# The first attention block and its feed-forward computed as single fp32 products

**Trace summary.** The page is one execution under the profiler, slowest core; times in us unless marked ns, Lnnn a source line. Parts: engine busy times, 40 slices in busy tenths (PEclk is TensorE's granted clock), DMA queues, the critical chain, the costliest instruction groups (busy, mean ns, idle before and its releaser), DMA issues.

```text
span 126.6 us, 2782 instructions; the slowest of 8 cores (125.6 to 126.6 us)
## 1 busy us (share of the span) xinstructions
PE 98.2 (78%) x985; PEld 75.8 (60%) x985; DVE 103.4 (82%) x331; ACT 79.3 (63%) x178; POOL 16.4 (13%) x42
## 2 busy tenths in 40 slices
PE   0072880659599999999997877979888978788992
PEld 0041540527399999999765767969764436354581
DVE  3576779988799999996677889999888995767981
ACT  4248749275589866492389799998373571373550
POOL 6242002002220000000300000000012002204900
PEclk9999999999999999999999999999999999999999
DMA  2799999999500000000000000000000000000001
GB/s 89 118 279 280 305 321 320 316 335 320 214 0 0 0 5 0 0 0 8 0 0 0 5 0 5 0 5 0 0 5 3 0 0 0 3 0 0 5 0 41
DMA packets 3281, 9.44 MB, mean 75 GB/s; under 512 B 500, under 2 KB 1268, under 8 KB 3268
## 3 DMA queue, kind: packets, MB, share of 16 engines
q1 hardware_dynamic: 3268, 9.26, 24.2%
HBM read 9.13 MB, written 0.13 MB: 73 GB/s over the span
## 4 chain that ended last, share of the span: by engine, by line
PE 49%; DVE 30%; issue 7%; ACT 7%; DMA 3%; POOL 1%; SPq 0%; DVEq 0%; ACTq 0%
PE bank L1334 9%; PE bank L1191 6%; PE bank L1193 5%; PE bank L1192 5%; PE bank L1205 5%; DVE experts L1079 3%; DVE experts L1083 3%; PE bank L1344 3%; DMA ctx_turned<-ctx_turned_dram 3%; PE bank L1371 2%; PE bank L1215 2%; PE bank L1399 2%; DVE weights_lo L911 2%; PE bank L1355 2%; DVE stats L768 2%
## 5 line engine op out<-in xcount | busy, mean ns | idle before, releaser
L656 ACT ACTIVATE hidden<-bank,vectors 128x256 f32<-128x256 f32 x32 | 12.3, 484 | 5.9 <-PE bank L1193 5.9
L1205 PE MATMUL bank<-identity,normed 128*128 128x128 f32 x14 | 4.2, 343 | 11.3 <-DVE normed L901 10.9
L1334 PE MATMUL bank<-experts,hidden 128*128 128x128 f32 x96 | 12.4, 278 | 0.0
L1334 PEld LDWEIGHTS bank<-experts,hidden 128*128 128x128 f32 x96 | 11.7, 192 | 0.1
L550 POOL TENSOR_TENSOR tail_rstd<-tail_var_eps,minus_half 128x2 f32<-128x2 f32 x6 | 4.1, 696 | 49.7 <-DVE tail_var_eps L872 49.7
L1205 PEld LDWEIGHTS bank<-identity,normed 128*128 128x128 f32 x14 | 2.1, 151 | 13.6 <-issue 6.5
L1083 DVE TENSOR_TENSOR experts<-experts 128x1024 f16<-128x1024 f32 (+1 forms) x9 | 9.7, 1100 | 0.6 <-ACT experts L687 0.6
L1215 PE MATMUL bank<-zeros 128*128 128x512 f16 x37 | 9.5, 379 | 0.3 <-DVE fp_hidden L803 0.3
L1191 PE MATMUL bank<-qT_hi,experts_in_hi 128*128 128x256 f16 x32 | 8.7, 273 | 0.7 <-DVE qT_lo L760 0.7
L680 ACT ACTIVATE experts<-bank 128x512 f32<-128x512 f32 x16 | 8.7, 602 | 0.3 <-PE bank L1371 0.2
L1193 PE MATMUL bank<-qT_lo,experts_in_hi 128*128 128x256 f16 x32 | 8.7, 273 | 0.0
(11 more groups left out here) (278 smaller groups left out, 315.3 us busy)
## 6 DMA issues: line engine op xcount, KB each, us to landing
experts<-experts_dram SPq DMA_DIRECT2D x8, 512.0 KB, 13.3
weights_stage<-weights_dram SPq DMA_DIRECT2D x3, 512.0 KB, 8.6
weights_stage<-weights_dram SPq DMA_DIRECT2D x1, 832.0 KB, 20.4
weights_stage<-weights_dram SPq DMA_DIRECT2D x1, 640.0 KB, 18.8
fp_weight_rows<-fp_rows_dram SPq DMA_DIRECT2D x1, 576.0 KB, 18.2
weights_stage<-weights_dram SPq DMA_DIRECT2D x1, 424.0 KB, 5.8
weights_stage<-weights_dram SPq DMA_DIRECT2D x1, 196.0 KB, 19.0
bias_rows<-bias_rows_dram SPq DMA_DIRECT2D x1, 131.2 KB
```

Of the source, the lines that this page charges most:

```text
L656: z = a.activation(HF[:, k % NH, i * T:(i + 1) * T], b[:, i * T:(i + 1) * T], ACT.Gelu, bias=VEC[:, m:m + 1], scale=1.0)
L1205: i = nc.tensor.transpose(b[0:rows, n * P:(n + 1) * P], src, IDENT[:, :])
L1334: mm(col(b, j), HF[:, u, h:h + P], w2(k, m), start=m == 0, stop=False)
```

**Old kernel.**

| what | before |
|---|---|
| time, median of 3 runs | 128.29 us (128.19 to 128.38) |
| the profiled execution's own time | 128.37 us |
| its span, slowest core (all cores 125.6 to 126.6 us) | 126.6 us |
| granted TensorE clock, all cores | 0.998 to 1.0 |
| TensorE busy | 98.2 us (78%) |
| VectorE busy | 103.4 us (82%) |
| ScalarE busy | 79.3 us (63%) |
| GpSimd busy | 16.4 us (13%) |
| chain that ended last | TensorE 49%, VectorE 30%, ScalarE 7%, issue 7%, DMA 3% |

**Task.**

```python
# first attention, q = layernorm(x)
attn = leaky_relu(ctx @ q.T, 0.1)                       # 256 x 256, fp32
attn = attn / (sqrt(sum(attn * attn, axis=queries) + 1e-8) + 1e-8)
a = softmax(attn.T * 9, axis=context)
w = a @ ctx
h, g = tanh([q, w] @ W_lin + b_lin), sigmoid([q, w] @ W_gate + b_gate)
x = x + tanh(g_xattn[0]) * (q * g + h * (1 - g))
# first feed-forward, z = layernorm(x)
logits = z @ gate_w.T + gate_b                          # top 2 of 8 lora experts
x = x + tanh(g_ffn[0]) * (z @ weight.T + bias + 2 * lora(z, top2(logits)))
# layer 1: decayed recurrence, 8 experts 128 -> 512 -> 128 with gelu, top 2
# layer 2: attention with 16 heads, fp4-quantized feed-forward
# layer 3: attention (k = ctx @ Wk + bk, v = ctx @ Wv + bv), 8 experts and a shared one
```

**Modification.** The first attention and the first feed-forward read fp32 operands whole, in one product each instead of three, and so do the keys and values of the fourth attention; the casts and low halves that served them are left out, and so are the splits of their weights. The second tile's sum of squares moves from ScalarE to VectorE, where the epsilon is the start value of the reduction; for the first tile it is an extra column whose square is 1e-8. The combination is rewritten with a part that needs no gates taken out ahead, and done tile by tile. The mixing product goes over the context tiles in its outer loop. Bias rows are loaded ahead of the first weights, and the steps of the head stand in another order.

```diff
+ROOT_EPS0 = 1e-4
...
+SPLIT_FROM = {"L0x": "L1g", "L3k": "L3r"}
 PIECES = []
 for _l, (_a, _z) in enumerate(LOADS):
-    _c, _end = AT[_a][0], min(AT[_z][0] + AT[_z][1], SPLIT_COLS)
+    _c, _end = AT[SPLIT_FROM.get(_a, _a)][0], min(AT[_z][0] + AT[_z][1], SPLIT_COLS)
...
-    o = [("norm", "a0"), ("ctx_turned", 0), ("norm_end", "a0"), ("scan", 0)] + turn("a0") + [("ctx_one", 0), ("scores0", 0), ("rec_turned", 0)]
-    o += [("norm", "c")] + both("leaky") + both("square0") + [("piece", 0), ("piece_low", 0), ("exp_scale", 0)]
-    o += [("gates_x", 0), ("bias", 0), ("bias_low", 0)] + both("exp0") + both("mix0") + [("gates_bias", 0), ("norm_end", "c")]
-    o += [("gate_tanh", 0), ("rec", 0), ("piece", 1), ("piece", 2), ("piece", 3)] + both("weigh0")
-    o += both("turn_w0") + both("gates0") + [("turn_c", 0), ("bias_low", 1), ("piece_low", 1)]
-
-    o += both("combine0") + [("norm", "f0"), ("piece", 4)] + [("w1", e) for e in range(EARLY_EXPERTS)] + [("piece_low", 2), ("w1_low", 0), ("norm_end", "f0"), ("piece_low", 3)] + turn("f0")
-    o += [("turn_c_low", 0), ("logits0", 0), ("base_x", 0), ("route", "0"), ("piece", 5), ("w1", EARLY_EXPERTS), ("lora_scale", 0), ("w1_low", 1)] + both("lora") + both("base0") + [("gelu_table", 0)]
+    o = [("norm", "a0"), ("ctx_turned", 0), ("norm_end", "a0")] + turn("a0") + [("gate_tanh", 0), ("norm", "c"), ("scan", 0), ("scores0", 0), ("rec_turned", 0)]
+    o += both("leaky") + both("square0") + [("bias", 0), ("exp_scale", 0), ("gates_x", 0)] + both("exp0") + [("query_part", 0), ("bias_low", 0)]
+    o += both("mix0") + [("gates_bias", 0), ("norm_end", "c"), ("rec", 0), ("bias", 1)] + both("weigh0") + both("turn_w0") + [("bias_low", 1), ("piece", 0), ("piece", 1)]
+    o += both("gates0") + [("turn_c", 0)] + both("combine0")
+    o += [("norm", "f0"), ("piece", 2)] + [("w1", e) for e in range(EARLY_EXPERTS)] + [("piece_low", 0), ("piece_low", 1), ("norm_end", "f0"), ("piece_low", 2)] + turn("f0")
+    o += [("turn_c_low", 0), ("logits0", 0), ("base_x", 0), ("route", "0"), ("piece", 3), ("piece", 4), ("w1", EARLY_EXPERTS), ("lora_scale", 0), ("w1_low", 0)] + both("lora") + both("base0") + [("gelu_table", 0)]
 
     o += [("k", 0), ("k", 1)] + both("add_base0") + [("norm", "a1"), ("k", 2), ("norm_end", "a1")]
-    o += [("norm", "f1"), ("k_low", 0), ("k", 3), ("norm_end", "f1")] + turn("f1")
-    o += [("h", 0), ("h", 1), ("k_low", 1), ("k_low", 2), ("h", 2), ("logits1", 0), ("k_low", 3), ("w1_low", 2), ("route", "1"), ("w1_low", 3), ("piece_low", 4), ("piece_low", 5)]
-
-
-    fill = [range(6 + 2 * e, min(8 + 2 * e, len(PIECES))) for e in range(E)]
+    o += [("norm", "f1"), ("w1_low", 1), ("k", 3), ("norm_end", "f1")] + turn("f1")
+    o += [("h", 0), ("h", 1), ("k_low", 0), ("k_low", 1), ("k_low", 2), ("h", 2), ("logits1", 0), ("k_low", 3), ("w1_low", 2), ("route", "1"), ("w1_low", 3), ("piece_low", 3), ("piece_low", 4)]
+
+
+    fill = [range(5 + 2 * e, min(7 + 2 * e, len(PIECES))) for e in range(E)]
...
-            sp.dma_start(CTX[:, :], dram["ctx"]).then_inc(EV["ctx_loaded"], 16)
+            sp.dma_start(CTX[:, :, 0:D], dram["ctx"].rearrange("p (t d) -> p t d", d=D)).then_inc(EV["ctx_loaded"], 16)
...
-                    pool.wait_ge(EV["square_eps"], 1)
+                    pool.wait_ge(EV["square_sum"], TT)
                     g.tensor_tensor(SM[:, 1, :], SM[:, 2, :], PHALF[:, :], ALU.pow).then_inc(EV["square_root"], 1)
-                if step == "ctx_one":
-
-                    pool.wait_ge(EV["ctx_one_high"], 1)
-                    g.tensor_tensor(C1L[:, :, 0:D], CTX[:, :].rearrange("p (t d) -> p t d", d=D), C1H[:, :, 0:D], ALU.subtract)\
-                        .then_inc(EV["ctx_one_low"], 1)
...
-                    act.wait_ge(EV["bias_loaded"], 32)
+                    act.wait_ge(EV["bias_loaded"], 16)
                     act.wait_ge(EV["rows_zeroed"], 2)
-                    a.copy(BIAS[0:BIAS_K, :], BROW[:, :]).then_inc(EV["bias_high"], 1)
+                    c = slice(0, 2 * D) if k == 0 else slice(2 * D, BIAS_COLS)
+                    a.copy(BIAS[0:BIAS_K, c], BROW[:, c]).then_inc(EV["bias_high"], 1)
                 if step == "rec":
...
-                    a.activation(LEAK[:, k, :], b[:, 0:T], ACT.Copy, scale=0.1).then_inc(EV["tenth_ready"], 1)
-                if step == "square0":
-
-                    act.wait_ge(EV["leaky_ready"], k + 1)
-                    a.activation(EXP0[:, k, :], LEAK[:, k, :], ACT.Square, accum_out=SM[:, 0, k:k + 1]).then_inc(EV["square_sum"], 1)
+                    a.activation(LEAK[:, k, 0:T], b[:, 0:T], ACT.Copy, scale=0.1).then_inc(EV["tenth_ready"], 1)
+                if step == "square0" and k == 0:
+
+                    act.wait_ge(EV["constants"], 2)
+                    act.wait_ge(EV["leaky_ready"], 1)
+                    a.activation(EXP0[:, 0, :], LEAK[:, 0, :], ACT.Square, accum_out=SM[:, 2, 0:1]).then_inc(EV["square_sum"], 1)
                 if step == "exp0":
                     act.wait_ge(EV["exp_scale"], 1)
-                    a.activation(EXP0[:, k, :], LEAK[:, k, :], ACT.Exp, scale=SM[:, 3, k:k + 1]).then_inc(EV["exp0_ready"], 1)
+                    a.activation(EXP0[:, k, 0:T], LEAK[:, k, 0:T], ACT.Exp, scale=SM[:, 3, k:k + 1]).then_inc(EV["exp0_ready"], 1)
                 if step == "turn_w0":
-                    high(("turn_w0", k), col(WTH, k), "wT_high")
+                    high(("turn_w0", k), col(WTF, k), "wT_ready")
                 if step == "gates0":
                     b = until_filled(act, "gates0", k)
                     a.activation(col(TMP, k), b[:, 0:D], ACT.Tanh)
-                    a.activation(col(TMP2, k), b[:, D:2 * D], ACT.Tanh, scale=0.5).then_inc(EV["gates0_tanh"], 1)
+                    a.activation(col(TMP2, k), b[:, D:2 * D], ACT.Tanh, scale=-0.5).then_inc(EV["gates0_tanh"], 1)
                 if step == "route" and k == "0":
                     act.wait_ge(EV["route_diff"], 1)
                     a.activation(RT[:, 1, :], RT[:, 0, :], ACT.Exp).then_inc(EV["route_exp"], 1)
                 if step == "lora":
-                    high(("lora", k), WTH[0:ER, k * P:(k + 1) * P], "lora_high", rows=slice(0, ER))
+                    high(("lora", k), LORA[:, k * P:(k + 1) * P], "lora_ready", rows=slice(0, ER))
...
-                if step == "ctx_turned":
-                    dve.wait_ge(EV["ctxT_high"], 1)
-                    V.tensor_tensor(CTL[:, :], CTX_T[:, :], CTH[:, :], ALU.subtract).then_inc(EV["ctxT_low"], 1)
...
-                    V.tensor_tensor(LEAK[:, k, :], bank("scores0", k)[:, 0:T], LEAK[:, k, :], ALU.max).then_inc(EV["leaky_ready"], 1)
+                    V.tensor_tensor(LEAK[:, k, 0:T], bank("scores0", k)[:, 0:T], LEAK[:, k, 0:T], ALU.max).then_inc(EV["leaky_ready"], 1)
                 if step == "square0" and k == 1:
 
-                    dve.wait_ge(EV["square_sum"], TT)
-                    V.tensor_scalar(SM[:, 2, :], SM[:, 0, :], 1e-8, None, ALU.add).then_inc(EV["square_eps"], 1)
+                    dve.wait_ge(EV["leaky_ready"], 2)
+                    V.tensor_tensor_reduce(SQUARE[:, :], LEAK[:, 1, 0:T], LEAK[:, 1, 0:T], 1.0, ROOT_EPS0 * ROOT_EPS0, ALU.mult, ALU.add, accum_out=SM[:, 2, 1:2])\
+                        .then_inc(EV["square_sum"], 1)
                 if step == "exp_scale":
                     dve.wait_ge(EV["square_root"], 1)
                     n = mark(V.tensor_scalar(SM[:, 4, :], SM[:, 1, :], 1e-8, 1.0 / 9.0, ALU.add, ALU.mult))
                     after(n)
                     V.reciprocal(SM[:, 3, :], SM[:, 4, :]).then_inc(EV["exp_scale"], 1)
-                if step == "exp0" and k == 1:
-                    n = [None] * TT
+                if step == "query_part":
+                    after(half0)
+                    dve.wait_ge(EV["normed"], TT)
                     for j in range(TT):
-                        dve.wait_ge(EV["exp0_ready"], j + 1)
-                        n[j] = mark(V.tensor_copy(E0H[:, j, :], EXP0[:, j, :]))
-                    for j in range(TT):
-                        after(n[j])
-                        V.tensor_tensor(E0L[:, j, :], EXP0[:, j, :], E0H[:, j, :], ALU.subtract).then_inc(EV["exp0_low"], 1)
-                if step == "weigh0" and k == 0:
-                    n = [None] * TT
-                    for j in range(TT):
-                        b = until_filled(dve, "mix0", j)
-                        n[j] = mark(V.reciprocal(SM[:, 4, j:j + 1], b[:, D:D + 1]))
-                    for j in range(TT):
-                        after(n[j])
-                        V.tensor_scalar(col(TMP, j), bank("mix0", j)[:, 0:D], SM[:, 4, j:j + 1], None, ALU.mult).then_inc(EV["weighted"], 1)
-                if step == "turn_w0":
-                    low(("turn_w0", k), col(WTL, k), col(WTH, k), "wT_low", "wT_high", k + 1)
-                if step == "combine0" and k == 0:
-
-                    n, m = [None] * TT, [None] * TT
-                    after(half0)
```

(127 more changed lines are left out.)

8 lines of the change are left out of this document (2 added, 6 removed).

**After the run.** Change in run time: -0.21%.

The changed kernel takes 127.94 us (127.72 to 128.09, 20 runs) against 128.16 us (127.86 to 128.52, 20 runs) before: a ratio of 0.9979, 95% interval 0.9971 to 0.9988. It is faster, by 0.2 us and not by the 3.6 us forecast; whether the gain is over 0.2%, as was forecast with 0.95, lies at the edge of the interval (0.12 to 0.29%).

The account below looks back on a forecast made before the run. Up to the second layer's feed-forward one dependent chain bounds the kernel, then gapless TensorE expert products from 34.5 us. Savings 0.9 + 1.6 + 0.9 - 0.3 + 0.8 - 0.3 = 3.6 us; 128.3 - 3.6 = 124.7 us, range 123.8 to 126.0.

Parts of the forecast that it names:

- one fp32 score product instead of three fp16 ones saves over a microsecond on TensorE: Scores of the first attention, ahead of the exponential: over 1 us less TensorE work, within the 0.9 us forecast there.
- the first feed-forward, forecast at 0.8 us less: First feed-forward: two low halves, a weight split before it and the lora low half go, saving 0.8 us.
- Up to the exponential: Start to the exponential at 12.09 us: cheaper scores, moved square, dropped epsilon add and weight split, against a later maximum; 0.9 us saved.
- The second square and the epsilon: Ahead of the exponential: second square moves to VectorE and the separate epsilon add leaves; part of the 0.9 us.
- The weight split that left: Ahead of the exponential: a 0.69 us weight split leaves; part of the 0.9 us.
- Mixing to combination: Exponential through gates and combination: 1.6 us from casts and low halves, 0.9 from gates and combination, less 0.3 for a weight cast.
- The late split ahead of the fifth hidden product: Second layer's experts: the fourth key low half makes the fifth hidden product wait, costing 0.3 us.
- The tail "off the chain": The tail of the kernel: it changes off the dependent chain only, so no time was counted.
- The way to slower that the prediction named: TensorE, less busy in the head, stays at half rate for about 9 us of expert products: costs 4.5 us; slower 0.03.

**Why the prediction was wrong.**

The change was forecast to save 3.6 us (124.7 us, range 123.8 to 126.0) and saved 0.2 (128.16 to 127.94 us, ratio 0.998). Its direction held. The main cause of the miss is the price of one fp32 product: it takes more TensorE time than the three fp16 products it replaces, where the forecast had it far cheaper. With every one of the new fp32 products issued as three 16-bit products over the same tiles (on their upper 16 bits, for the time alone), and nothing else changed, the kernel took 126.2 us instead of 127.9. That is 2.3 us under the kernel before by the ratio (0.982), so this price is some 2.0 of the 3.4 us that are missing (1.1 to 2.9 by the intervals of the two ratios). The rest is missing even then: 0.4 of it is the slower power told below, and the traces put the remainder in gains of the first attention and the first feed-forward that were set too high.

- **The step that failed: "one fp32 score product instead of three fp16 ones saves over a microsecond on TensorE".** No row was named for it, and it could not be. Before, the six fp16 products of both score tiles took 1.24 us together (7.68 to 8.92 on the slowest core); after, the two fp32 ones took 1.83 (6.37 to 8.20). The step costs 0.6 us where over 1 was to be saved, and the first score bank was ready 1.22 us after its product began, against 0.84. The only row at hand with such products was 0.95 us for "x8" of the experts' second matrix. An fp32 product leaves two records, so that is four products of 128 columns, 0.24 us each, against an estimated 0.17 for three fp16 ones. Read as eight, it makes an fp32 product look cheaper than three fp16 ones; but even then it gives 0.3 us at the scores, at the half rate of the head, and not over a microsecond.
- **Four passes.** "FP8 and Floating Point Precision" of the Trainium skill, section "TensorE Precision Notes", counts four passes through the array for true fp32. The trace agrees: four mixing products of 129 columns took 1.78 us on the slowest core, 0.45 each, where one fp16 product of that shape had taken 0.11 at the same rate. By the four passes, as an estimate from the Trainium skill's count, each product would have stood in the sum as a loss of a third.
- **Short products were mis-sized more.** The logits, 72 columns, took 0.47 us as one fp32 product against 0.18 as three fp16 ones; four passes instead of three would explain 0.24. The weight load is the likely reason: 0.50 us for the fp32 operand, 0.10 to 0.14 for each fp16 one. No run separates the two. "TensorE: Matmul & The Clock Gate" of the Trainium skill, section "Weight-path perf modes — Fast Weight Load (FWL) and DoubleRow", has the fast load on for 128 weights of a type other than fp32; the loads in the trace agree. The lora product had been two fp16 products and not three: both tiles took 0.40 us before and 1.15 after. So the first feed-forward, forecast at 0.8 us less, became 0.65 us longer on both cores compared (8.50 to 9.15). With three 16-bit products for each it took 8.11 us, 0.39 less than before and half of what was forecast.
- **Up to the exponential, 0.9 us forecast:** 1.12 us on the slowest core, but 0.16 on core 4. The larger number is mostly the start, and that is luck. Before, the slowest core began its first turn at 6.24 us and core 4 at 5.31: its x arrived 0.40 us later, and so did its turned context, whose split then stood ahead of the turn. After, it is 5.18 to 5.30 on all eight cores. From the first turn to the exponential the change gained only 0.13 us (5.85 to 5.72). The second square and the epsilon gave 0.27. The weight split that left, 0.69 us long, gave 0.14, since most of it had run while VectorE waited for GpSimd's power. The fp32 score products took 0.28 back.
- **Mixing to combination, 2.2 us forecast:** 2.04 us on core 4 and 0.82 on the slowest. Without the casts and low halves the mixing starts 0.72 us after the exponential instead of 1.71 on the slowest core. What splits the cores is the rate of the products: up to what follows, the four mixing products took 0.97 us on core 4 and 1.78 on core 1, and the twelve fp16 ones before 1.26, at the slow rate. The record gives a granted clock of 1.0 to all of them. So core 4 comes near the forecast by luck: its fp32 products ran at the fast rate, which the forecast had not counted on. In all 20 runs at least one core was late, with a span of 125.9 us or more, and the slowest core is the time.
- **An effect on another engine was missed, 0.37 us.** A split that reads two SBUF tensors was moved beside GpSimd's power of the second layer's second norm, and the power took 1.07 us instead of 0.70. "SBUF — State Buffer" of the Trainium skill, section "SBUF: two separate sides", says that VectorE with two SBUF inputs and GpSimd lock each other out of a shared port pair; the rows agree. With the split moved away and a key split, which reads a bank, in its old place, the power took 0.69 us again, and the kernel 127.5 us, 0.6 less by the ratios together with the next point.
- **The late split ahead of the fifth hidden product, 0.3 us forecast:** 0.25 us (a key low half on VectorE moved into that place). Right.
- **The tail "off the chain", 0 forecast:** 0.2 to 0.3 us on every core. From the first expert's second product to the end took 88.61 to 88.72 us on the eight cores before and 88.85 to 88.98 after. The keys and values of the fourth attention, three fp32 products against nine fp16 ones, took 1.04 us instead of 0.78, and the next turn waited behind them. With all the new fp32 products as three 16-bit ones, the stretch was back at 88.62 to 88.68 us on all eight cores. So this was a term put at nothing, by the same price.
- **The way to slower that the prediction named, a clock that stays low under the experts' products,** did not happen in the change: the hidden products ran 0.11 us apart on all eight cores. It did come where the head got shorter: on one core with three 16-bit products, and with products of zeros in TensorE's idle time in the head. Nor does the mean clock, 0.932 to 0.959 after and mostly 0.998 to 1.0 before, stand for a loss. Before, 256 columns took 0.21 us up to 31.3 us on the slowest core, which is 1.2 GHz, while the record said 1.0; after, they took the same 0.21 from 27.0 to 29.5 us, and the record said 0.5. Only the second had risen first, and so had a fall to record. With three 16-bit products, a core with no recorded fall and one with a fall spanned 123.7 and 123.3 us.

What stays open is how much of the two-group split of the cores would go with another order of the head. With 28 products of zeros in TensorE's idle time there, the second layer's first turn began at 29.8 us instead of 32.3 on the slowest core. The hidden products then ran at half rate, and the kernel took 127.85 us.

**What to carry to other kernels.**

Price an fp32 product from its own rows: count the records that one product leaves, and look at the weight load for short ones. Here it cost 1.3 to 1.5 times three fp16 products in the scores, the mixing and the fourth layer's keys and values, 1.7 times in the base product of 128 columns (0.56 us against 0.32 at half rate) and 2.6 times at 72. So it can pay only where the casts and low halves that it saves on the chain are longer than what the products add. Ask of a removed operation whether its engine was waiting while it ran: the 0.69 us split was worth 0.14. Before moving work of VectorE into a wait for GpSimd, see whether it reads two SBUF tensors. Where a kernel's time is that of the slowest core, read a short and a long core both: here the spans fell by 0.7 us on one and 0.4 on the other, for different reasons.

**What the runs showed of the hardware.**

- A granted clock of 1.0 in the record is no proof of 2.4 GHz at the start of a program: 256 fp16 columns took 0.21 us there, and 0.11 later. The distance between products is the better gauge.
- With 39 products of zeros put into TensorE's idle time up to the hidden products, two or four neighbouring cores went to a granted clock of 0.81 from about 30 us on, in six executions of six, while the other cores of the same die stayed at 1.0. With 28 of them, none ahead of the hidden products, it came in none of ten timed executions, on another chip. The kernel before had cores at 0.81 to 0.87 in one of seven executions on the first chip and in one of twenty on the other, so more than one cause is possible.
- The fall that follows idle time moves with the work: with the head kept busy the key products ended near 27.3 us instead of 31.1, 2.5 us of idle time and a fall (0.50 from 31 to 36 us) came just ahead of the hidden products, and these ran 0.21 us apart instead of 0.11.
- A GpSimd power of 128x2 took 1.07 us beside a VectorE split with two SBUF inputs, and 0.69 beside one that reads a bank.
